# Router steps, zeroing stores and constant matmuls are moved in a two-layer decoder kernel

## The diff under test

The router of a group takes three steps of the loop instead of four; its last part is split into two. The ranking on TensorE comes one step earlier, and GpSimd's list of sends inside the loop starts at step 13 with 26 of 64. The zeroing of slots goes from step 3 to step 6, that of the return area from steps 4 to 7 to steps 7 to 10. The shared expert's first gate and up products go from the loop's last step to the step before. `keep_busy`, matmuls on constants whose result nobody reads, stands three times before the experts and five times before the shift layer.

```diff
@@ -852,7 +852,7 @@
                 if t < NB:
                     scores(t, 0)
                 if ranked_at(t):
-                    rank_rows0(pe, t, (t - RG - 9) // RG)
+                    rank_rows0(pe, t, (t - RG - 8) // RG)
                 if 2 <= t < NB + 2:
                     scores_T(t, 0)
                 if 3 <= t < NB + 3:
@@ -863,7 +863,7 @@
                     await_count(pe, S["att_ready"], t - 3)
                     weigh(pe, t - 3, 0, 0, 0)
                 if 6 <= t < NB + 6:
-                    turn_rows0(pe, t, t - 6)
+                    turn_rows0(pe, t, t - 6, (t - RG - 4) // RG)
                 if 1 <= t < 3:
                     keep_busy(pe, 0, 3 - t)
                 if t < NB:
@@ -874,7 +874,7 @@
                 if 3 <= t < NB + 3:
                     weigh(pe, t - 3, 0, 1, 0)
                 if t == NB + 3:
-                    gate_up0(pe, 0)
+                    gate_up0(pe, 1)
                 if 6 <= t < NB + 6:
                     route_logits0(pe, t - 6)
                 if 2 <= t < NB + 2:
@@ -883,15 +883,16 @@
                     pe.wait_ge(S["e_ready"], HX * (t - 3) + 8)
                     weigh(pe, t - 3, 1, 0, 0)
                     weigh(pe, t - 3, 1, 1, 0).then_inc(S["pv_done"], 1)
+                if t == NB + 2:
+                    gate_up0(pe, 0)
                 if t < NB:
                     maxima(t)
-            turn_rows0(pe, NB + 4, NB - 2)
+            turn_rows0(pe, NB + 4, NB - 2, 2)
             route_logits0(pe, NB - 2)
             rank_rows0(pe, NB + 5, 2)
-            gate_up0(pe, 1)
-            turn_rows0(pe, NB + 5, NB - 1)
+            gate_up0(pe, 2)
+            turn_rows0(pe, NB + 5, NB - 1, 3)
             route_logits0(pe, NB - 1)
-            gate_up0(pe, 2)
             gate_up0(pe, 3)
             down0(pe, 0, done + NB)
             rank_rows0(pe, NB + 9, 3)
@@ -1003,9 +1004,8 @@
                             stats_part(dve, count, b, j)
                     route0_at(dve, t, par)
 
-            route0(dve, 2, 4)
             hidden0(dve, 0)
-            for part in range(5, 8):
+            for part in range(5, 9):
                 route0(dve, 2, part)
             hidden0(dve, 1)
             route0(dve, 3, 0)
@@ -1081,8 +1081,9 @@
 
         def cross0_gpsimd(pool, rdone):
             S = cross
-            SENT_AT = {RG + 10 + b: [(b, k) for k in range(TOP0)] for b in range(RG + 1)}
-            SENT_AT[NB + 3] = [(RG + 1, 0)]
+            parts = [(b, k) for b in range(NB) for k in range(TOP0)]
+            SENT_AT = {13: parts[0:4], 14: parts[4:9], 15: parts[9:14], 16: parts[14:16],
+                       17: parts[16:20], 18: parts[20:24], 19: parts[24:26]}
             for t in range(NB + 5):
                 if 1 <= t <= NB:
                     pool.wait_ge(S["mx_ready"], 2 * t)
@@ -1108,9 +1109,8 @@
                                           table("back_to").rearrange("p (b k) -> p b k", k=TOP0)
                                           ).then_inc(back_to_ready, 1)
 
-            for b in range(RG + 1, NB):
-                for k in range(1 if b == RG + 1 else 0, TOP0):
-                    send_slots(pool, b, k)
+            for b, k in parts[26:]:
+                send_slots(pool, b, k)
 
         def scale_row(pool, b, done):
 
@@ -1153,12 +1153,12 @@
                 if t == 1:
                     sp.wait_ge(x_ready, NB)
                     load_router_inputs(sp)
-                if t == 3:
+                if t == 6:
                     zero_slots(sp)
                 if t == 4:
                     load_shift_inputs(sp)
-                for b in range(4 * (t - 4), 4 * (t - 3)):
-                    if t >= 4 and b < NB:
+                for b in range(4 * (t - 7), 4 * (t - 6)):
+                    if t >= 7 and b < NB:
                         zero_back(sp, b)
 
         def cross1_tensor(pe, done):
@@ -1370,11 +1370,11 @@
                 if t >= 1:
                     load_contextT(sp, t - 1, NB + t - 1)
 
-        def turn_rows0(pe, t, r):
+        def turn_rows0(pe, t, r, taken):
             pe.wait_ge(m_h_ready, r + 1)
             pe.wait_ge(cross["mx_ready"], 2 * min(t, NB))
             await_count(pe, m_s_ready, r)
-            await_count(pe, r_taken, (t - RG - 5) // RG)
+            await_count(pe, r_taken, taken)
             for i in range(KT):
                 mm = nc.tensor.transpose(bank[:, 3, i * T:(i + 1) * T], rows[:, r, i * 128:(i + 1) * 128], ident)
             mm.then_inc(m_hT_in_psum, 1)
@@ -1390,7 +1390,7 @@
 
         def ranked_at(t):
 
-            return t >= RG + 9 and t % RG == 1
+            return t >= RG + 8 and t % RG == 0
 
         def rank_rows0(pe, t, g):
             pe.wait_ge(m_hot_ready, g + 1)
@@ -1523,7 +1523,6 @@
                 hold(dve)
                 top8(best)
             elif part == 2:
-                await_count(dve, m_hot_ready, g)
                 seq(tt(r_hot[:, :, 0:TOPG, 0:GROUPS],
                        iota[:, 0:GROUPS].unsqueeze(1).unsqueeze(2).to_broadcast([128, RG, TOPG, GROUPS]),
                        r_pick[:, :, 0:TOPG].unsqueeze(3).to_broadcast([128, RG, TOPG, GROUPS]), ALU.is_equal))
@@ -1556,7 +1555,7 @@
                    ALU.mult).then_inc(r_taken, 1)
                 seq(nc.vector.tensor_reduce(r_all[:, :], r_chosen[:, :, :].rearrange("p b e -> p e b"), AX.X, ALU.add))
                 seq(tt(r_seen[:, :], r_seen[:, :], r_all[:, :], ALU.add))
-            else:
+            elif part == 7:
                 dve.wait_ge(r_taken, g + 1)
                 seq(nc.vector.tensor_reduce(rank, r_t[:, :, :, :], AX.X, ALU.add))
                 count.did(ts(over, rank, float(CAP), DROPPED, ALU.is_ge, ALU.mult))
@@ -1565,13 +1564,16 @@
                                                    rank.rearrange("p b k -> p (b k)"), ALU.mult, ALU.add))
                 seq(tt(slot, slot, over, ALU.add))
                 seq(ts(rows[:, at, D + 2 * TOP0:ROW], slot, 1.0, None, ALU.add))
+            else:
+                hold(dve)
                 ts(m_slot[:, at, :], slot, float(SLOTS), None, ALU.min).then_inc(m_slot_ready, 1)
 
         def route0_at(dve, t, half):
 
             g = (t - RG - 6) // RG
             if t >= RG + 6 and g < NB // RG:
-                route0(dve, g, 2 * ((t - RG - 6) % RG) + half)
+                for part in (((0,), (1,)), ((2,), (3, 4)), ((6, 7), (5, 8)), ((), ()))[(t - RG - 6) % RG][half]:
+                    route0(dve, g, part)
 
         def send_slots(pool, b, k):
 
@@ -1616,6 +1618,7 @@
                                      start=True, stop=True).then_inc(d_y_in_psum, 1)
 
             pe.wait_ge(x_ready, 3 * NB)
+            keep_busy(pe, 0, 3)
             for n in range(EX0 + 3):
                 step(n, n, buffer_uses(n))
 
@@ -1774,6 +1777,7 @@
                                           f_affine[:, 1, t:t + 1], start=(t == 0), stop=(t == KT - 1))
             mm.then_inc(f_pe, 1)
             pe.wait_ge(f_setup, 1)
+            keep_busy(pe, 7, 5)
             for n in range(NB + 5):
                 step(n, n, buffer_uses(n))
                 if 1 <= n < LEAD:
```

## The program it belongs to

```python
x = x + _L0_attn_ref(_layernorm(x), ...)
x = x + _L0_xattn_ref(_layernorm(x), ctx, ctx)       # 8 heads of 32
x = x + _L0_ffn_ref(_layernorm(x), ...)              # as follows
    sc = sigmoid(x @ router_w.T) + e_bias            # 32 experts in 8 groups
    group_scores = top_k(groups of sc, 2).sum; keep the 3 best groups; top 4 experts
    pos = rank of a token within its expert; valid = pos < 80
    Xp = x[slots_token]                              # 32 experts x 80 slots
    Y = (silu(Xp @ W_gate) * (Xp @ W_up)) @ W_down
    out = scatter_add(Y * slots_w) + silu(x @ shared_gate.T) * (x @ shared_up.T) @ shared_down.T
x = x + _L1_attn_ref(_layernorm(x), ...)             # shift, normalise, decay scan
x = x + _L1_xattn_ref(...);  x = x + _L1_ffn_ref(...)  # 8 experts, top 2
```

## The kernel as it stood

| what | before |
|---|---|
| median of 3 runs | 912.11 us (906.7 to 912.3) |
| profiled execution | 914.68 us, span 912.8 us |
| TensorE busy | 786.1 us (86%), mean granted clock 0.924 |
| VectorE / ScalarE / GpSimd busy | 578.0 / 400.5 / 367.6 us |
| granted clock by slices of 22.8 us, in tenths, 456 to 570 us | 7, 8, 9, 7, 6 |

### One profiled run, no edit

The page is one execution under the profiler, slowest core; times in us unless marked ns, Lnnn a source line. Parts: engine busy times, 40 slices in busy tenths (PEclk is TensorE's granted clock), DMA queues, the critical chain, the costliest instruction groups (busy, mean ns, idle before and its releaser), DMA issues. The chain is left out here.

```text
span 912.8 us, 21846 instructions
## 1 busy us (share of the span) xinstructions
PE 786.1 (86%) x7619; PEld 493.5 (54%) x7619; DVE 578.0 (63%) x1796; ACT 400.5 (44%) x1067; POOL 367.6 (40%) x496
## 2 busy tenths in 40 slices
PE   1899999888899999988949957998999999889980
PEld 0566666654555555554536635664455555458860
DVE  5878888835445577757716756886555665565554
ACT  1344444321466666652103322443587876214440
POOL 4100001103112323676753546785344465633550
PEclk9989999989899999988978976998799999789995
DMA  4990000001555000240016948320111111124437
GB/s 159 425 408 14 3 2 3 2 2 54 166 217 201 26 25 26 69 137 6 4 32 175 303 148 291 102 88 1 36 37 36 31 54 42 70 81 131 147 114 276
DMA packets 71499, 94.49 MB, mean 104 GB/s; under 512 B 12183, under 2 KB 62513, under 8 KB 70240
## 3 DMA queue, kind: packets, MB, share of 16 engines
q1 hardware_dynamic: 63376, 82.10, 27.4%
q0 software_dynamic: 8016, 11.00, 3.6%
HBM read 50.03 MB, written 52.77 MB: 113 GB/s over the span
## 5 line engine op out<-in xcount | busy, mean ns | idle before, releaser
L912 ACT ACTIVATE c_e<-bank 128x512 f32<-128x512 f32 x256 | 132.1, 603 | 71.3 <-PE bank L830 49.5
L984 DVE TENSOR_REDUCE c_max<-bank 128x2 f32<-128x512 f32 x128 | 83.1, 683 | 68.6 <-PE bank L807 68.5
L446 POOL TENSOR_TENSOR rstd<-moments,minus_half 128x1 f32<-128x1 f32 x80 | 47.8, 602 | 193.3 <-DVE moments L440 193.2
L783 PE MATMUL bank<-c_e,c_vT 128*32 128x256 f32 x1024 | 70.2, 393 | 5.8 <-DVE c_att L972 5.7
L1583 POOL DMA_INDIRECT xp_dram<-both,m_slot x64 | 64.1, 1002 | 20.7 <-issue 19.5
L783 PE MATMUL bank<-c_e,const 128*32 128x256 f32 x1024 | 69.2, 388 | 0.0
L1091 POOL TENSOR_TENSOR c_q<-c_qm,c_mx 128x512 f32<-128x512 f32 x16 | 20.3, 1268 | 111.8 <-ACT c_mx L934 111.8
L830 PE MATMUL bank<-c_q,c_k 32*128 32x256 f32 x512 | 58.4, 414 | 4.4 <-DVE c_max L984 4.0
L2266 POOL DMA_INDIRECT back_dram<-c_e,t_to x39 | 38.0, 973 | 41.2 <-DVE t_to L2220 29.6
L591 ACT ACTIVATE a_pT<-bank 76x512 f32<-76x512 f32 x64 | 32.7, 591 | 49.1 <-PE bank L518 49.1
L783 PEld LDWEIGHTS bank<-c_e,c_vT 128*32 128x32 f32 x1024 | 27.5, 110 | 43.1 <-issue 31.9
(11 more groups left out here) (298 smaller groups left out, 1834.2 us busy)
## 6 DMA issues: line engine op xcount, KB each, us to landing
xp_dram<-c_e SPq DMA_DIRECT2D x8, 2048.0 KB, 23.0
both<-back_dram SPq DMA_DIRECT2D x24, 512.0 KB, 4.1
back_dram<-both SPq DMA_DIRECT2D x16, 512.0 KB, 4.4
wgu<-in_W_gu SPq DMA_DIRECT2D x32, 256.0 KB, 3.9
d_x<-xp_dram SPq DMA_DIRECT2D x39, 128.5 KB, 2.1
c_vT_in<-in_contextT SPq DMA_DIRECT2D x32, 128.0 KB
wdn<-in_W_down SPq DMA_DIRECT2D x32, 128.0 KB, 4.7
xp_dram<-both SPq DMA_DIRECT2D x5, 536.0 KB, 4.8
```

The lines of the kernel that those rows point to most:

```text
L446: nc.gpsimd.tensor_tensor(rstd[:, bass.ds(b, 1)], moments[:, b, 1:2], minus_half[:, 0:1], ALU.pow).then_inc(ready or rstd_ready, 1)
L783: mm = nc.tensor.matmul(bank[32 * j:32 * j + 32, pv, den * D:den * D + D], w, c_e[:, b % 2, par, j, half * D:half * D + D], start=(par == ...
L912: nc.scalar.activation(c_e[:, b % 2, par, j, :], bank[:, banks[j], :], ACT.Exp, scale=scale).then_inc(cross["e_ready"], 1)
L984: nc.vector.tensor_reduce(c_max[:, t % 2, 0, :, at:at + 1], bank[:, ring0(t, 8 * par + j), :].rearrange("p (a m) -> p a m", a=2), AX.X, AL ...
```

## A guess before measuring

Around the first cross attention's end the prediction took GpSimd's indirect sends as the bound, and TensorE in the stage of the score matmuls. Its terms, -5.1 - 3.5 - 1.5 + 1.5 = -8.6, gave 903.5 us, range 897.5 to 910.5.

## Measured

Run time went down by 1.1%.

The changed kernel takes 901.77 us (median of 15 runs, 899.24 to 907.67) against 912.30 us (15 runs, 906.70 to 915.97): 10.5 us less by the medians. The ratio is 0.9894, interval 0.9875 to 0.9913, which is 9.7 us less (7.9 to 11.4). The profiled execution took 901.23 us, its span 899.4 us.

What follows compares the result with a forecast made beforehand.

Steps and rivals of the forecast that it cites:

- the router's loss: Router's third step: VectorE work of about 5.7 us beside 6.8 us in a step of 11.3 us overflows twice: +1.5 us.
- the sends: End of the first cross attention: four fewer indirect sends by GpSimd behind the loop, 1.28 us apart, never waiting: -5.1 us.
- the keys: Score matmuls lost 3.44 us to keys queued behind the zeroing in SyncE's queue; zeroing later saves about 3.5 us.
- the clock: Constant products before experts and shift layer fit into idle time; a warmer clock at each stage's start: -1.5 us in all.
- idling again: Condition on the constant products: they save less than 1 us apiece if TensorE idles again before its data come.
- The early gate-and-up products: Shared expert's products moved a step earlier fill TensorE's stalls, but sends end the stage: 0 us.

## Afterwards

### Why the prediction was right, and where its terms were off

The forecast was 903.5 us, 8.6 us less than before; measured were 901.77 us and 10.5 us less. The change gains at two places of about equal size. The context's keys no longer queue behind the zeroing, which is worth 4.9 us in the profiles. And fewer sends of routed rows stand behind the loop, 3.8 us, by which the experts' rows also come soon enough behind the constant products for TensorE to enter the experts at its higher clock, 2.1 us more. A loss of 2.9 us by the router stands against them. The mechanisms of the gains were forecast, that of the router's loss was not; that the total came so near is in part luck, since the sends were taken 1.3 us too high and the keys 1.4 us too low, the clock 0.6 us too low and the router's loss 1.4 us too low.

Keys. The forecast was 3.5 us, the wait for keys in step 4. With the zeroing alone put back the kernel took 906.43 us, 4.7 us more by the medians, 2.2 us by the ratios to the kernel before in the same rounds. From the second scores of step 3 to the first scores of step 12, 102.1 and 102.3 us pass in the two kernels that zero early and leave the wait as it was, and 97.3 us on average in the five that zero late (95.8 to 99.3): 4.9 us. Up to the first scores of step 6 it is 7.4 us, of which 2.5 are lost again over the steps where the zeroing now stands. The mechanism was right and the term somewhat small: the queue lags over more than one step. With the wait of step 4 filled by constant products the next step waited 2.98 us for its keys, instead of 0.49 us in the kernel before, and the kernel took 910.38 us. The lower clock behind the wait, which looked like the missing part, was worth 1.0 us up to the next step's keys, and the filling won nothing.

Sends. The forecast was 5.1 us, four sends at 1.28 us, on the ground that the sends behind the loop never wait and only their number counts. That step failed in part: with fewer sends ahead of it, GpSimd came to the third group before VectorE had its slots and waited 1.2 us more than between other sends. From block 15's residual to the last send 54.9 us pass on average in the five profiles with the new list, against 58.7 us in the three with the old one: 3.8 us. Putting the list alone back cost more, 5.9 us (907.64 us), because the experts then started 4.81 us after the constant products and lost 2.0 us at the lower clock.

Constant products. The forecast was 1.5 us, 1 us a place, less if TensorE idles again before its data come. Without all eight the kernel took 905.85 us, 4.1 us more, and without the five before the shift layer alone 902.31 us, 0.5 us more; so those before the experts are worth nearly all of it. In the profiles the experts take 59.6 us where TensorE idled 1.3 us before them and 61.7 us where it idled 4.8 us or longer, four kernels each: 2.1 us. The rest of the 4.1 us is within the runs' spread. The condition in the forecast, idling again, decided the matter: with router, list of sends and order put back, the same products ended 10.30 us before the rows, and the experts took 61.7 us, as without any. The Trainium skill, "TensorE: Matmul & The Clock Gate", section "Why this matters for your kernels", warns of idle gaps between bursts of matmuls, as the clock falls in them; the trace agrees, with a clock of 0.64 behind the gap of 4.81 us and 1.00 behind 1.29 us.

Router. The forecast was a loss of 1.5 us, by VectorE overflowing twice in a crowded step. The size was too small and the place wrong. The crowded step 12 delayed the next residual by 0.4 us, which was made good a step later. The loss is at the loop's end, where step 16 has no scores of its own left: TensorE comes to the ranking at once and waits 1.58 us for VectorE's choice, and the ranking now precedes block 13's last products. From block 12's residual to block 15's 27.9 us pass on average in the six profiles of the three-step router and 25.0 us in the two of the four-step one: 2.9 us lost. All six have the wait; in the two where the clock then fell, the changed kernel's among them, the stretch takes 28.9 us, in the other four 27.4. The list of sends isn't the cause, for with the old list and the new router the stretch takes 28.8 us, and the moved gate-and-up products stand behind block 15's last products in both programs.

Together: -4.9 - 3.8 - 2.1 + 2.9 = -7.9 us by the stages, against 10.5 us by the medians and 9.7 by the ratio (7.9 to 11.4); where the remaining 2 us or so arise isn't shown. With router, sends and order put back together the kernel took 905.11 us, 3.3 us more, close to 3.8 + 2.1 - 2.9 = 3.0. The early gate-and-up products, forecast at 0, were not tried alone.

### What to carry to other kernels

Put bulk stores that nobody waits for behind the loads that the next step needs, and judge the gain over several steps of the queue, not by the one wait that the trace names: filling that wait moved it to the next step. Constant products kept TensorE's clock only where they ended just before the data came (1.29 us here, not 4.81), so whatever moves either end of the gap changes their worth. When work is drawn together into fewer steps, look at the last steps of the loop, where the work that used to hide a wait is missing.

### What the runs showed of the hardware

The same code ran at different clocks from one execution to the next. Attention, which no edit touched, added block 11 between 171.5 and 175.0 us in eight profiles, and the kernel before spread from 906.70 to 918.05 us over its runs. A single profile therefore can't price a part of a few microseconds: the two profiles differ by 13.4 us in span and the medians by 10.5 us. Of the 13.4 us, 1.4 us arose behind the last residual of the second cross attention, in code that is the same in both, and 2.7 us in the shift layer's first blocks, which the kernel without any of the added constant products ran as quickly as the changed one; the attention, also unchanged, took 1.35 us more in the changed kernel.

In some places a short pause was followed by a fall of the clock a little later, though dense work came at once. In the changed kernel TensorE waited 2.42 us for the fourth group's choice, until 439.31 us, and then ran the ranking and the gate-and-up products without a pause (8.73 us for 16, 7.03 us for the next 16 gate-and-up products). Windows of the changed kernel, the granted clock third from the end:

```profile
438.00:440.00 2.00, 0.69 (x6) 0.69 (x7) 1.90 (x5) 0.00 (x0) 1.39 (x3) 1.00 0.02 0
440.00:442.00 2.00, 2.00 (x8) 1.06 (x8) 1.93 (x4) 0.00 (x0) 1.70 (x2) 0.68 0.03 2
442.00:444.00 2.00, 2.00 (x4) 0.94 (x3) 1.83 (x8) 0.00 (x0) 1.39 (x3) 0.50 0.04 6
444.00:446.00 2.00, 2.00 (x5) 0.83 (x5) 1.75 (x8) 0.14 (x1) 1.56 (x2) 0.96 0.02 0
```

All six kernels with the three-step router pause there, for 2.36 to 2.52 us, and in all six the clock falls to 0.50 behind it. The two with the four-step router don't pause there and keep 1.00. A shorter pause did it only at times: the 1.58 us ahead of the second group's ranking lowered the clock in two of the six profiles. In the changed kernel the 16 score products behind it took 2.09 us; in the kernel with the zeroing put back, behind the same pause, 1.15 us:

```profile
391.08 0.46 PE L1399 MATMUL bank<-r_chosen,const 128*128 128x128 f32 x2 [1.58 <-DVE r_chosen L1540]
...
392.37 1.15 PE L830 MATMUL bank<-c_q,c_k 32*128 32x256 f32 x16
```
